# The residual rows of an eight-core transformer kernel, added by accumulating loads in the feed-forward stage

## The diff under test

GpSimd no longer loads rows of `x` in the attention and no longer adds the bias row to them. VectorE's operation on a block takes the bias row `at_b2bc` as its second input and writes `at_xr`; it waits for the store of three blocks before where it waited for GpSimd. In the sign layers, each load of `x1p_h` into a slot of `ff_xo` is followed by a second transfer on GpSimd's queue, which adds the 128 rows of `x` (512 KB) to the slot as it lands, and VectorE waits for that one. These transfers stand in GpSimd's order between the loads of the weights of layer 1. The rows of `x` are read once in both kernels for this sum. Removing the semaphores `ld_r` and `gp_b` and passing `x` to the stage are left out of the diff below.

```diff
@@ -367,14 +366,6 @@
                     gpsimd.wait_ge(gp_zp, n_zp)
                     gpsimd.tensor_add(out=c, in0=c, in1=zp[:, 0:512]).then_inc(gp_z, 1)
 
-        def load_r(i):
-            gpsimd.dma_start(out=xrs[i % 3][:], in_=x_dram[i * 128:(i + 1) * 128, :]).then_inc(ld_r[i % 3], 16)
-
-        def add_b2(i):
-            gpsimd.wait_ge(ld_r[i % 3], 16 * (i // 3 + 1))
-            r = xrs[i % 3][:]
-            gpsimd.tensor_add(out=r, in0=r, in1=b2bc[:]).then_inc(gp_b, 1)
-
         gpsimd.wait_ge(ld_c, 16 * N_C)
         for q in range(NCH):
             for a in range(q + 1):
...
@@ -403,13 +394,6 @@
                             gpsimd.wait_ge(st_s[p], 16 * 8)
                         gpsimd.wait_ge(pe_tx, NTT)
                         gpsimd.dma_start(out=b2bc[:], in_=d["d_b2_row"][0:1, :].partition_broadcast(128)).then_inc(ld_b2, 16)
-                    if q == NCH - 1 and a == 4 and h == 0:
-                        gpsimd.wait_ge(pe_e, 4 * _sb(3, 7) + 4)
-                        load_r(0)
-                        load_r(1)
-                    if q == NCH - 1 and a == 6:
-                        gpsimd.wait_ge(ld_b2, 16)
-                        add_b2(h)
 
                     if q == NCH - 1:
                         for pos in range(8):
...
@@ -423,16 +407,12 @@
             gpsimd.wait_ge(dve_o, i + 1)
             gpsimd.dma_start(out=x1p_dram[i * 128:(i + 1) * 128, :],
                              in_=xrs[i % 3][:]).then_inc(st_o[i % 3], 16)
-            if i and i + 2 < NTT:
-                gpsimd.wait_ge(st_o[(i - 1) % 3], 16 * ((i - 1) // 3 + 1))
-                load_r(i + 2)
 
         def load_n(c):
             if c:
                 gpsimd.wait_ge(dve_a, 4 * c)
             gpsimd.dma_start(out=w1n[:], in_=d["d_w1N"][:, c * 4096:(c + 1) * 4096]).then_inc(ld_n, 16)
 
-        load_r(2)
         for s in range(NCH):
             order = [(1.0, 3, 0)]
             for pos in range(8):
...
@@ -440,19 +420,13 @@
                     order.append((3 * pos + 7.5, 0, pos))
             for r in range(4):
                 order.append((8 * (r + 1) + 0.5, 1, r))
-                if r:
-                    order.append((8 * r + 4.5, 2, r))
-                elif s:
-                    order.append((4.5, 2, 0))
             for _, kind, n in sorted(order):
                 if kind == 3:
                     load_n(s)
                 elif kind == 0:
                     total(s + 1, n)
-                elif kind == 1:
+                else:
                     row(4 * s + n)
-                elif 4 * s + n >= 2:
-                    add_b2(4 * s + n)
     bl.gpsimd(pool_prog)
 
     def pe_prog(tensor):
...
@@ -849,11 +823,17 @@
         def rows(i):
             s, r = i // 4, i % 4
             vector.wait_ge(pe_c, i + 1)
-            vector.wait_ge(gp_b, i + 1)
             vector.wait_ge(dve_inv, s + 1)
-            x = xrs[i % 3][:]
-            vector.scalar_tensor_tensor(out=x, in0=pfe[i % 2][:], scalar=inv[:, (s % 2) * 4 + r:(s % 2) * 4 + r + 1],
-                                        in1=x, op0=ALU.mult, op1=ALU.add).then_inc(dve_o, 1)
+            if i == 0:
+                vector.wait_ge(ld_b2, 16)
+                vector.wait_ge(pe_e, 4 * (_sb(7, 7) + 1))
+            elif i == 2:
+                for b in range(4):
+                    vector.wait_ge(st_e[b], 16 * n_half // 4)
+            elif i >= 3:
+                vector.wait_ge(st_o[i % 3], 16 * (i // 3))
+            vector.scalar_tensor_tensor(out=xrs[i % 3][:], in0=pfe[i % 2][:], scalar=inv[:, (s % 2) * 4 + r:(s % 2) * 4 + r + 1],
+                                        in1=b2bc[:], op0=ALU.mult, op1=ALU.add).then_inc(dve_o, 1)
 
         def size1(c, jj):
             vector.wait_ge(ld_n, 16 * (c + 1))
...
@@ -1087,7 +1068,7 @@
             if i == 2:
                 sync.wait_ge(at_st_o[2], 16 * (29 // 3 + 1))
             load_x(i)
-        sync.wait_ge(att["gp_b"], NTT)
+        sync.wait_ge(at_dve_o, NTT)
         load_xc(1)
         sync.wait_ge(pe_h, NTT)
         load_xc(2)
...
@@ -1135,16 +1116,27 @@
             gpsimd.dma_start(out=wst[:, (c % 4) * 4096:(c % 4 + 1) * 4096].rearrange("p (j n) -> p j n", j=4),
                              in_=d["d_w2T"].rearrange("(j p) n -> p j n", p=128)[:, 4 * c:4 * c + 4, :]).then_inc(ld_w2[c], 16)
 
+        def add_x(i):
+            gpsimd.wait_ge(ld_x[i % 4], 16 * (i // 4 + 1))
+            gpsimd.dma_start(out=xo[:, (i % 4) * D:(i % 4 + 1) * D], in_=x_dram[i * 128:(i + 1) * 128, :],
+                             accum_op=ALU.add).then_inc(ld_a[i % 4], 16)
+
+        for i in range(4):
+            add_x(i)
         gpsimd.wait_ge(act_s, NTT)
         gpsimd.wait_ge(dve_2, 8)
         gpsimd.dma_start(out=fg_wv[:].rearrange("p (k n) -> p k n", k=NKT),
                          in_=d["d_WvT"].rearrange("(k p) n -> p k n", p=128)).then_inc(fg_sem["ld_wv"], 16)
+        for i in range(4, 16):
+            add_x(i)
         gpsimd.wait_ge(fg_act, 9)
         for g in range(4):
             gpsimd.dma_start(
                 out=fg_win[:].rearrange("p (k n) -> p k n", k=NKT)[:, :, g * 512:(g + 1) * 512],
                 in_=d["d_WinT"].rearrange("(k p) n -> p k n", p=128)[:, :, g * 512:(g + 1) * 512]).then_inc(fg_sem["ld_win%d" % g], 16)
 
+        for i in range(16, NTT):
+            add_x(i)
         gpsimd.wait_ge(pe_h, NTT * NCH)
         gpsimd.dma_start(out=fg_wout[:].rearrange("p (k n) -> p k n", k=NTILE),
                          in_=d["d_WoutT"].rearrange("(k p) n -> p k n", p=128)).then_inc(fg_sem["ld_wout"], 16)
...
@@ -1395,7 +1387,7 @@
             elif i >= 2 and (i < 8 or i % 4 >= 2):
                 keep(i - 2)
             vector.tensor_mul(out=po[i % 2][:], in0=po[i % 2][:], in1=a2[:]).then_inc(dve_g, 1)
-            vector.wait_ge(ld_x[i % 4], 16 * (i // 4 + 1))
+            vector.wait_ge(ld_a[i % 4], 16 * (i // 4 + 1))
             vector.wait_ge(dve_g, i + 1)
             vector.tensor_add(out=x, in0=po[i % 2][:], in1=x).then_inc(dve_o, 1)
             vector.wait_ge(dve_o, i + 1)
```

More of the change, by code:

```diff
@@ L249, in stage_attn @@
     ld_e = [sem("ld_e%d" % b) for b in range(3)]
-    ld_r = [sem("ld_r%d" % b) for b in range(3)]
     st_o = [sem("st_o%d" % b) for b in range(3)]
@@ L259, in stage_attn @@
     dve_inv, dve_o, dve_1, dve_0 = sem("dve_inv"), sem("dve_o"), sem("dve_1"), sem("dve_0")
-    gp_0, gp_band, gp_b, gp_z, gp_zp = sem("gp_0"), sem("gp_band"), sem("gp_b"), sem("gp_z"), sem("gp_zp")
+    gp_0, gp_band, gp_z, gp_zp = sem("gp_0"), sem("gp_band"), sem("gp_z"), sem("gp_zp")
     ld_s = [[sem("ld_s%d%d" % (b, p)) for p in range(2)] for b in range(2)]
@@ L937, in stage_attn @@
     ctx.at = dict(a1=a1, warm=warm, epsc=epsc, st_xT=st_xT, st_s=st_s, st_o=st_o, pe_t=pe_t, pe_c=pe_c, pe_mr=pe_mr, act_mr=act_mr,
-                  dve_te=dve_te, dve_ct=dve_ct, dve_inv=dve_inv, dve_o=dve_o, dve_a=dve_a, dve_a1=dve_a1, gp_b=gp_b, gp_z=gp_z)
+                  dve_te=dve_te, dve_ct=dve_ct, dve_inv=dve_inv, dve_o=dve_o, dve_a=dve_a, dve_a1=dve_a1, gp_z=gp_z)
 def place_fg(ctx):
@@ L987, in place_fg, with stage_ffn @@
     ctx.fg, ctx.fg_sem = t, sems
-def stage_ffn(ctx, xn_dram, x1p_dram, s1_dram, x1_dram, xn1_dram):
+def stage_ffn(ctx, x_dram, xn_dram, x1p_dram, s1_dram, x1_dram, xn1_dram):
     nc, bl, es = ctx.nc, ctx.block, ctx.es
@@ L1044, in stage_ffn @@
     ld_x = [sem("ld_x%d" % b) for b in range(4)]
+    ld_a = [sem("ld_a%d" % b) for b in range(4)]
     st_x = [sem("st_x%d" % b) for b in range(4)]
@@ L1786, in build @@
         place_fg(ctx)
-        stage_ffn(ctx, ctx.t["d_xnC_h"], ctx.t["d_x1p_h"], ctx.t["d_s1_h"], ctx.t["d_x1_h"], ctx.t["d_xn1C_h"])
+        stage_ffn(ctx, ctx.t["d_x"], ctx.t["d_xnC_h"], ctx.t["d_x1p_h"], ctx.t["d_s1_h"], ctx.t["d_x1_h"], ctx.t["d_xn1C_h"])
         stage_fg(ctx, ctx.t["d_xn1C_h"], ctx.t["d_x1_h"], ctx.t["d_out"])
```

## What the kernel has to compute

```python
def _L0_attn_ref(x, W, b):
    f = x @ W + b
    e = jnp.einsum('bsd,btd->bst', f, f)
    e = e + distance_bias(S)[None, :, :]
    a = jax.nn.softmax(e, axis=-1)
    return jnp.einsum('bst,btd->bsd', a, f)

def _L0_ffn_ref(x, w1, b1, w2, b2):        # bw = alpha * sign(w), alpha = mean |w| of a row
    h = jax.nn.gelu(jnp.einsum('bsd,hd->bsh', x, bw1) + b1, approximate=False)
    return jnp.einsum('bsh,dh->bsd', h, bw2) + b2

xn = _layernorm(x, axis=-1)
x = x + _L0_attn_ref(xn, W, b) + _L0_ffn_ref(xn, w1, b1, w2, b2)     # layer 0
xn = _layernorm(x, axis=-1)
x = x + _L1_attn_ref(xn, ...) + _L1_ffn_ref(xn, ...)                 # layer 1
```

## Where the time went without the edit

| | us |
|---|---|
| time, median of 3 runs (lowest to highest) | 2533.13 (2532.01 to 2533.5) |
| the profiled execution | 2536.35 |
| its span on the slowest core, core 4 (all cores: 2527.2 to 2534.8) | 2534.8 |
| busy in that span: PE | 2477.1 (98%) |
| VectorE, ScalarE, GpSimd | 1221.8, 740.0, 467.3 |
| from 720 to 840: PE busy, GpSimd busy, granted clock | 118.29, 98.62, 1.00 |
| from 840 to 960: PE busy, GpSimd busy, granted clock | 113.03, 56.29, 0.97 |
| from 1055 to 1840 (second sign layer), share of time that the DMA engines were busy | 0.25 to 0.31 |

### Profiler output for the unedited kernel

One profiled execution on the slowest core, in us unless ns is written; L12 is line 12 of the kernel. 1 busy time (PEld: TensorE's weight loads), 2 busy tenths in 40 slices (PEclk: granted clock), 3 DMA queues, 4 the chain that ended last, 5 costly groups with the idle time before them and its releaser, 6 DMA issues.

```text
span 2534.8 us, 33774 instructions; the slowest of 8 cores (2527.2 to 2534.8 us)
## 1 busy us (share of the span) xinstructions
PE 2477.1 (98%) x12292; PEld 1170.6 (46%) x12496; DVE 1221.8 (48%) x1407; ACT 740.0 (29%) x1084; POOL 467.3 (18%) x527
## 2 busy tenths in 40 slices
PE   8999998999999899999999999999999999999998
PEld 5554444544444444444444444444444444444443
DVE  5656657334445338134333121120377975676562
ACT  3455455432222227303251322314021122112210
POOL 0111112345678920000000000000011210121100
PEclk9999999999999999999999999999999999999999
DMA  8789869777787875322217121111732012202210
GB/s 218 176 205 203 181 177 265 223 218 218 226 226 210 238 163 107 68 87 56 68 50 149 31 70 46 54 51 50 134 79 83 34 59 75 84 25 67 75 67 34
DMA packets 132130, 307.38 MB, mean 121 GB/s; under 512 B 41728, under 2 KB 70784, under 8 KB 122752
## 3 DMA queue, kind: packets, MB, share of 16 engines
q1 hardware_dynamic: 93376, 189.33, 24.1%
q0 software_dynamic: 36288, 111.68, 20.1%
q10 hardware_dynamic: 2304, 4.20, 0.6%
HBM read 235.97 MB, written 109.05 MB: 136 GB/s over the span
## 4 chain that ended last, share of the span: by engine, by line
PE 86%; DMA 3%; POOL 3%; issue 3%; DVE 2%; ACT 2%; DVEq 0%; ACTq 0%; SPq 0%; POOLq 0%
PE ff_po L1201 17%; PE ff_ph L1183 17%; PE at_fe L577 12%; PE fg_ps L1552 8%; PE at_fe L542 8%; PE fg_po L1570 4%; PE fg_pm L1570 4%; PE at_fe L528 4%; PE fg_ps L1528 3%; PE fg_pm L1577 2%; PE fg_po L1577 2%; DMA e_h<-at_est 1%; POOL at_zp L359 1%; PE fg_pm L1565 1%; DMA at_xt<-x 1%
## 5 line engine op out<-in xcount | busy, mean ns | idle before, releaser
L577 PE MATMUL at_fe<-at_fT,at_aT 128*128 128x512 bf16 x1999 | 449.6, 381 | 6.6 <-DVE at_xr L855 4.1
L1201 PE MATMUL ff_po<-ff_sw,ff_hC 128*128 128x512 fp8e4 x2048 | 447.2, 379 | 0.3 <-ACT ff_sw L1236 0.3
L1183 PE MATMUL ff_ph<-ff_xc,ff_sw 128*128 128x512 bf16 x2002 | 440.7, 379 | 6.2 <-ACT ff_hC L1244 3.8
L1183 PEld LDWEIGHTS ff_ph<-ff_xc,ff_sw 128*128 128x128 fp8e4 x2048 | 199.7, 98 | 245.4 <-issue 6.5
L577 PEld LDWEIGHTS at_fe<-at_fT,at_aT 128*128 128x128 bf16 x2048 | 199.2, 98 | 238.8 <-issue 12.3
L1201 PEld LDWEIGHTS ff_po<-ff_sw,ff_hC 128*128 128x128 bf16 x2048 | 199.3, 98 | 236.9 <-issue 1.4
L1244 ACT ACTIVATE ff_hC<-ff_ph,ff_b,at_a 128x512 bf16<-128x512 f32 x256 | 198.3, 777 | 262.5 <-PE ff_ph L1183 262.2
L542 PE MATMUL at_fe<-at_fC 128*128 128x512 bf16 x1121 | 257.0, 382 | 4.2 <-ACT at_fC L689 1.0
L1552 PE MATMUL fg_ps<-fg_xn,fg_win 128*128 128x512 bf16 x1000 | 230.6, 381 | 1.4
L1637 ACT ACTIVATE fg_acts<-fg_ps,fg_binc 128x512 bf16<-128x512 f32 x128 | 86.7, 687 | 450.0 <-DVE fg_dec L1721 443.0
L542 PEld LDWEIGHTS at_fe<-at_fC 128*128 128x128 bf16 x1152 | 111.2, 98 | 129.8 <-issue 7.8
(11 more groups left out here) (150 smaller groups left out, 2506.2 us busy)
## 6 DMA issues: line engine op xcount, KB each, us to landing
at_ein<-e_h SPq DMA_DIRECT2D x64, 1024.0 KB, 8.6
e_h<-at_est POOLq DMA_DIRECT2D x72, 512.0 KB, 9.4
at_xt<-x SPq DMA_DIRECT2D x32, 512.0 KB, 8.0
at_xr<-x POOLq DMA_DIRECT2D x32, 512.0 KB, 9.1
x1p_h<-at_xr POOLq DMA_DIRECT2D x32, 512.0 KB, 6.5
ff_xo<-x1p_h SPq DMA_DIRECT2D x32, 512.0 KB, 4.9
x_h<-ff_xo SPq DMA_DIRECT2D x32, 512.0 KB, 2.9
fg_xo<-x_h SPq DMA_DIRECT2D x32, 512.0 KB, 6.2
```

Source lines behind the costliest of these rows:

```text
L577: ins = tensor.matmul(pfe[i % 2][:, n * 512:(n + 1) * 512], aT[s % 2][:, t * 2048 + b * 512 + r * 128:t * 2048 + b * 512 + (r + 1) * 128], ...
L1183: ins = tensor.matmul(ph[r % 2][:], sw1[:, o:o + 128], xc[:, (1 - q % 2) * 4096 + k * 512:(1 - q % 2) * 4096 + (k + 1) * 512], start=(k == ...
L1201: ins = tensor.matmul(po[i % 2][:, n * 512:(n + 1) * 512], hC(q)[:, j * 512 + s * 128:j * 512 + (s + 1) * 128], sw2[:, j * 1024 + n * 512: ...
```

## On the chip

Change in run time: -0.46%.

The changed kernel takes 2524.26 us (median; lowest 2521.66) where the kernel before, in the same comparison, takes 2533.38 us (2532.01 to 2533.83). The ratio is 0.9954, with a 95% interval of 0.9941 to 0.9968. A later comparison of the same two kernels gave 0.9953 (0.9937 to 0.9969). Executions in which the cores of one die ran at a lower clock, two of the five of the changed kernel, are left out of every ratio and of the times of the experiments; without them the changed kernel's median here is 2521.82 us. So the change is faster, by 9 us between the medians of all executions and by 11.6 us without those two.

What follows compares the result with a forecast made beforehand. The prediction took PE, busy 98% of the span, to bound the kernel. Waits of 6.5 us and about half a microsecond of clock were to go, giving 2526 us, with a range of 2520 to 2534 us.

Steps and rivals of the forecast that it cites:

- a gain of 7 us and no loss: Whole kernel: 6.5 us of PE's waits plus about half a microsecond of clock won, later transfers costing nothing.
- three waits of PE in the weighted sums: Last third of the weighted sums: two waits for VectorE, 4.1 us, and one for GpSimd, 2.4 us, all go.
- half a microsecond of clock: Last third of the weighted sums: granted clock fell to 0.97; about half a microsecond counted as coming back.
- the last third of the weighted sums: Where the change was said to act: PE waited three times there, 6.5 us, with GpSimd behind.
- this slack: Sign layers: slot reloaded 28 us before VectorE needs it, another block in hand, so a chain of some 18 us fits.
- the forecast's way to be slower: Sign layers: accumulating transfer over 35 us makes each block a few us late, about 2570 us; slower by over 0.2%: 0.10.
- the later load of `WoutT`: Before layer 1: 4 MB start 25 to 30 us later, take 36.3 us, needed about 1895 us, long after 1840.

## Looking back

### Why the prediction was right, and what it missed

The prediction was 2526 us, between 2520 and 2534, and faster with a chance of 0.62. The kernel took 2524.26 us, 0.9954 of before. The main cause of this outcome is that GpSimd no longer loads and adds the residual rows beside the attention, which brings PE to the sign layers 23 to 29 us earlier. The change also moves two large loads onto moments in which other transfers are urgent, and with them the later stages become longer by 3 to 16 us; on core 5, the slowest, by 6.9 and 9.5 us, so that its span ends 8.8 us shorter. The forecast named a gain of 7 us and no loss; the gain was more than three times as large and the loss was there. That the time came out close is luck in that respect: the two errors offset each other.

- **That three waits of PE in the weighted sums, 6.5 us, would go, because GpSimd was behind with its additions: right in kind and size.** All three are gone on every core (5.5 to 6.7 us). With only the additions put back, two waits of 2.2 and 1.2 to 1.8 us return on every core and the weighted sums take 481.2 us instead of 474.0; with only the loads put back they stay at 474.1 us.
- **That these waits and half a microsecond of clock are all that the weighted sums give: mis-sized.** They became 12.9 us shorter on core 5. PE's waits in them were 9.7 us in the kernel before (3.3 and 2.4 of the kind named, and 4.0 in three smaller waits, 3.0 for ScalarE and 1.0 for VectorE, which the prediction did not name and which are gone too). The rest is clock: PE's busy time fell from 477.2 to 473.9 us, 3.3 us. From 877 to 883 us the clock was granted at 0.50 of 2.4 GHz, the lower of its two levels, behind PE's wait of 2.4 us. After the change the mean granted clock of the weighted sums is 1.00.
- **That the change acts in the last third of the weighted sums: incomplete.** The end of the scores was left out, and it gives 12.2 us in the median over the cores. With only the loads back the first weighted sum came at 433.5 us instead of 425.0: the two loads of 512 KB stood among the score stores in one queue, whose landing took 18 to 19 instead of 11 to 13 us, and ScalarE had no free tile of the four into which it copies the scores. With only the additions back it came at 432.1 us, because VectorE's maxima took 2.58 instead of 0.69 us beside an addition. Beside them, two kernels in which this part was as in the changed one started at 426.5 and 426.9 us, so the loads are worth 6.6 to 7.0 us and the additions 5.2 to 5.6 us; together they cover the 12.2 us. A part of it is again clock, given back with the waits: from 380 to 460 us the mean granted clock was 0.91 to 0.96 on the eight cores before, and 1.00 on all of them after.
- **That the accumulating transfers, which add the rows of `x` to a slot reloaded 28 us before VectorE needs it, fit into this slack: right.** They landed 5.8 us after issue in the median, VectorE's use of the slot waited for none on any core, and the forecast's way to be slower, a transfer of over 35 us, did not come about.
- **That the later load of `WoutT` costs nothing, since it is needed at 1895 us: the step that failed.** It was ready in time. But its 4 MB, issued behind the last accumulating transfer, fell on the stores of the last blocks: a store of 256 KB landed after 19.9 us, where it took 9.8 us in the same stretch before, and VectorE and PE wait for it. PE's wait for VectorE's first comparison in layer 1 rose from at most 3.0 us to 4.2 to 6.6 us, with 3 us of clock behind it on core 5 (0.95 over 60 us). With the load issued about 31 us earlier, ahead of the last accumulating transfer, that wait is at most 1.0 us, the logits take 635.1 instead of 642.4 us and the kernel 0.9928 of before.
- **What it didn't name at all:** the load of the second chunk of the sign layers' input, 1 MB, had waited for GpSimd's last addition and now waits for VectorE's last block, because that block reads the bias row, in whose place the chunk goes. So on core 5 it starts 1.8 us behind the first matmul of the sign layers where it started 7.8 us ahead of it, and 1 us ahead of the first load of `w2`, which then lands after 19.9 instead of 9.5 us. `w2` are the weights of the second sign layer, whose signs ScalarE takes, and PE then waits 5.3 to 5.5 us for ScalarE on the slowest cores. Held back until the first `w2` loads have landed, the chunk costs the first sign layer nothing (847.6 us on every core, as before), and the kernel takes 0.9932 of before; with both loads moved it takes 0.9906, 2509.89 us beside 2534.57.

Why the waits that the two loads cause differ between cores (0.6 to 5.5 us for the input chunk, 4.2 to 6.6 us for `WoutT`) is open. When the additions were put back alone, in a form that takes 1.90 instead of 2.35 us, 7.2 of the 13 us came back: the clock in full, the waits by half. That the rest hangs on the additions' length is likely, but not shown.

### What to carry to other kernels

When work leaves a queue or an engine, list what had waited for it or stood behind it: each such transfer starts at another time, and the question is not only whether it is ready when it is needed but what it runs beside. A load that nobody waits for can still cost PE several microseconds by making a small store late. And a small operation on GpSimd is not free when PE isn't waiting for GpSimd: here an addition of 1.90 us held up VectorE by 1.89 us, and two loads in GpSimd's queue held up its stores by 5 us or more.

### What the hardware showed that was not expected

An elementwise operation of VectorE with two SBUF inputs of 128x512 float32 took 0.69 us alone and 2.58 us when a GpSimd addition of 1.90 us ran beside it; in the kernel before, one of 128x2048 took 4.56 instead of 2.28 us beside an addition of 2.36 us. An accumulating load of 512 KB in GpSimd's queue landed 5.8 us after issue in the median, hardly later than the plain load of 5.2 us before it into the same tile. While the weights of layer 1 were loaded (1790 to 1840 us on core 5), the DMA engines were busy all the time at 202 GB/s, where the end of the scores reached over 400 GB/s in some slices of 1.5 us.
